# First attention: the output projection in 16-bit halves instead of FP32, and its parts placed in other units

## The diff under test

The attended tokens go first into a small FP32 buffer (`o_raw`, two units deep). ScalarE copies each unit from there to 16 bits (`o` high), and VectorE or GpSimd subtracts to get the low half, four units of a batch each; which four goes by the parity of the batch. `u_out` is split in two halves once, ahead of the batches. The projection becomes three 16-bit products for each head and tile instead of one FP32 product, done in units 5 to 7 (first tile) and 1 to 3 (second tile) in shares of 5, 5 and 6 heads; before, it ran in all eight units. The scales change (`SELECT`, `US`), and the residual multiplies by `OUT_SCALE` as it adds. The normalisation no longer waits for the projection to free `o`, but for the halves of two units earlier. In the diff the first `low_o` is of GpSimd, `high_o` of ScalarE, and what stands between `high_o` and `project_out` of VectorE, first its normalisation and then its own `low_o`, which runs at the end of a unit.

```diff
-HEADS = (0, 4, 7, 10, 16), (0, 4, 8, 12, 16)
+HEADS = (0, 5, 10, 16)
+
+LOW_POOL = (0, 1, 2, 7), (4, 5, 6, 7)
+LOW_DVE = tuple(tuple(k for k in range(8) if k not in units) for units in LOW_POOL)
...
-    o = sb("o", [P, H0, S], FP32)
+    o_raw = sb("o_raw", [P, 2, 512], FP32)
+    o = sb("o", [P, 2, H0, S], F16)
...
-    u_out = sb("u_out", [P, H0, D], FP32)
+    u_out = sb("u_out", [P, 2, H0, D], F16)
...
+    def o_split(engine, b, par, k):
+        for done, units in ((o_low_pool, LOW_POOL[par]), (o_low_dve, LOW_DVE[par])):
+            count = sum(1 for unit in units if unit <= k)
+            if count:
+                engine.wait_ge(done, at(b, 4, count))
...
+        def low_o(b, par, k):
+            if k in LOW_POOL[par]:
+                pool.wait_ge(o_high, at(b, UNITS, k + 1))
+                g.tensor_tensor(o_of(1, k), o_raw_of(k), o_of(0, k), ALU.subtract).then_inc(o_low_pool, 1)
...
                 if is_in(b, 0, B):
                     low(b, u)
+                if u == 0 and is_in(b, 2, B + 2):
+                    low_o(b - 2, n, UNITS - 1)
+                if u and is_in(b, 1, B + 1):
+                    low_o(b - 1, 1 - n, u - 1)
...
+        def high_o(b, k):
+            act.wait_ge(o_ready, at(b, UNITS, k + 1))
+            if k % 4 == 0 and past(b, 1):
+                act.wait_ge(proj_full, at(b, 2, k // 4 - 1))
+            s.activation(o_of(0, k), o_raw_of(k), ACT.Copy).then_inc(o_high, 1)
...
                 if attends:
                     exp_high(b, u)
+                if u == 0 and is_in(b, 2, B + 2):
+                    high_o(b - 2, UNITS - 1)
+                if u and is_in(b, 1, B + 1):
+                    high_o(b - 1, u - 1)
...
             if k % 4 == 0:
                 dve.wait_ge(num_ready, at(b, UNITS, k + 4))
-                if past(b, 1):
-                    dve.wait_ge(proj_full, at(b, 2, k // 4 - 1))
-            c = k // 2
-            d.tensor_tensor(o[:, :, 64 * c:64 * c + 64].rearrange("p h (k s j) -> p k s h j", k=2, s=2)[:, :, k % 2, :, :],
-                            aux[:, :].rearrange("p (k h j) -> p k h j", k=2, h=H0),
-                            num[:, par, 2 * k:2 * k + 2, :].rearrange("p k (h j) -> p k h j", h=H0),
+            if k >= 2:
+                o_split(dve, b, par, k - 2)
+            elif past(b, 1):
+                o_split(dve, b - 1, 1 - par, k + UNITS - 2)
+            d.tensor_tensor(o_raw[:, k % 2, :], aux[:, :], num[:, par, 2 * k:2 * k + 2, :].rearrange("p k q -> p (k q)"),
                             ALU.mult).then_inc(o_ready, 1)
...
+        def low_o(b, par, k):
+            if k in LOW_DVE[par]:
+                dve.wait_ge(o_high, at(b, UNITS, k + 1))
+                d.tensor_tensor(o_of(1, k), o_raw_of(k), o_of(0, k), ALU.subtract).then_inc(o_low_dve, 1)
...
-        def project_out(b, part):
...
+        def project_out(b, par, tile, part):
+            first, end = HEADS[part:part + 2]
+            if part == 0:
+                if tile == 0 and past(b, 1):
+                    pe.wait_ge(x_updated, at(b, 1, 0))
+                if fixed(b) and b == 0:
+                    pe.wait_ge(u_ready, 4)
+                o_split(pe, b, par, 4 * tile + 3)
+            out, tokens = proj[:, P * tile:P * tile + P], slice(P * tile, P * tile + P)
             for h in range(first, end):
-                last = t.matmul(proj[:, P * tile:P * tile + P], o[:, h, P * tile:P * tile + P], u_out[:, h, :],
-                                start=(h == 0), stop=(h == H0 - 1))
+                t.matmul(out, o[:, 0, h, tokens], u_out[:, 0, h, :], start=(h == 0), stop=False)
+                t.matmul(out, o[:, 0, h, tokens], u_out[:, 1, h, :], start=False, stop=False)
+                last = t.matmul(out, o[:, 1, h, tokens], u_out[:, 0, h, :], start=False, stop=(h == H0 - 1))
...
-                if u < 4:
-                    if second:
-                        project_out(b - 2, u + 4)
-                elif u > 4:
-                    if before:
-                        project_out(b - 1, u - 4)
+                if 1 <= u < 4 and second:
+                    project_out(b - 2, n, 1, u - 1)
+                if u > 4 and before:
+                    project_out(b - 1, 1 - n, 0, u - 5)
                 beside(u, 2)
-                if u == 4 and before:
-                    project_out(b - 1, 0)
```

## The program it belongs to

```python
def _L0_attn_ref(hidden_states, w_q, w_k, w_v, w_o):
    B, S, D = hidden_states.shape
    H, Dh = (NUM_HEADS, HEAD_DIM)
    scaling = Dh ** (-0.5)
    q = (hidden_states @ w_q).reshape(B, S, H, Dh)
    k = (hidden_states @ w_k).reshape(B, S, H, Dh)
    v = (hidden_states @ w_v).reshape(B, S, H, Dh)
    mask = dilated_mask(S)
    scores = jnp.einsum('bqhd,bkhd->bhqk', q, k) * scaling + mask[None, None]
    attn = jax.nn.softmax(scores.astype(jnp.float32), axis=-1).astype(q.dtype)
    out = jnp.einsum('bhqk,bkhd->bqhd', attn, v).reshape(B, S, H * Dh)
    return out @ w_o
...
x = x + _L0_attn_ref(_layernorm(x, axis=-1), L0_attn_w_q, L0_attn_w_k, L0_attn_w_v, L0_attn_w_o)
x = x + _L0_ffn_ref(...)
x = x + _L1_attn_ref(...)
x = x + _L1_ffn_ref(...)
```

## Where the time went without the edit

| what | value |
|---|---|
| measured time, median of 3 | 1139.85 us |
| profiled execution, its own time | 1147.9 us |
| its span in the profile | 1146.3 us |
| PE busy | 948.2 us (83%) |
| PEld busy (weight loads, beside PE) | 705.5 us (62%) |
| DVE busy | 824.2 us (72%) |
| ACT busy | 685.5 us (60%) |
| POOL busy | 509.7 us (44%) |
| projection, MATMUL records (two for each FP32 product) | 1024, 139.1 us busy |

### Profiler output for the unedited kernel

One profiled execution on the slowest core, in us unless ns is written; L12 is line 12 of the kernel. 1 busy time (PEld: TensorE's weight loads), 2 busy tenths in 40 slices (PEclk: granted clock), 3 DMA queues, 4 the chain that ended last, 5 costly groups with the idle time before them and its releaser, 6 DMA issues. The chain is left out here.

```text
span 1146.3 us, 26639 instructions
## 1 busy us (share of the span) xinstructions
PE 948.2 (83%) x9152; PEld 705.5 (62%) x9152; DVE 824.2 (72%) x1905; ACT 685.5 (60%) x1320; POOL 509.7 (44%) x650
## 2 busy tenths in 40 slices
PE   4889899998989898985158889893599999998497
PEld 3577787887878787875025666553145555554265
DVE  4676778888888888754237776773588889984495
ACT  3676666666766576650036666662167777777385
POOL 4353354747464555562530011013777777730142
PEclk9799999999999999997569999997579999999799
DMA  8232222212122122201042233101111111110012
GB/s 184 70 90 71 62 68 72 53 44 62 43 54 50 45 47 54 49 17 32 16 136 74 74 105 112 50 29 42 49 48 49 52 51 51 51 38 2 1 28 47
DMA packets 104561, 65.11 MB, mean 57 GB/s; under 512 B 17684, under 2 KB 100085, under 8 KB 104465
## 3 DMA queue, kind: packets, MB, share of 16 engines
q1 hardware_dynamic: 88384, 45.59, 16.2%
q0 software_dynamic: 5760, 13.02, 3.6%
q10 hardware_dynamic: 10320, 5.24, 1.6%
HBM read 29.43 MB, written 18.87 MB: 42 GB/s over the span
## 5 line engine op out<-in xcount | busy, mean ns | idle before, releaser
L438 POOL TENSOR_TENSOR prob_l<-prob,prob_h 128x512 f16<-128x512 f32 x128 | 148.7, 1162 | 196.5 <-ACT prob_h L530 145.3
L1666 ACT ACTIVATE prob<-bank 128x512 f32<-128x512 f32 x256 | 148.3, 610 | 56.4 <-PE bank L1850 56.4
L1749 DVE TENSOR_REDUCE stat<-bank 128x2 f32<-128x512 f32 x256 | 164.1, 684 | 15.2 <-PE bank L1860 13.1
L527 ACT ACTIVATE prob<-bank,mask 128x512 f32<-128x512 f32 x128 | 88.0, 688 | 92.6 <-PE bank L934 89.7
L979 PE MATMUL bank<-u_out,o 128*128 128x128 f32 x1024 | 139.1, 280 | 0.2 <-DVE o L695 0.2
L661 DVE TENSOR_TENSOR q<-bank,q 128x512 f16<-128x512 f32 x128 | 87.8, 687 | 60.3 <-ACT q L518 59.2
L979 PEld LDWEIGHTS bank<-u_out,o 128*128 128x128 f32 x1024 | 127.3, 196 | 1.7 <-DVE o L695 0.4
L934 PE MATMUL bank<-q,xk 128*128 128x256 f16 x768 | 106.1, 275 | 7.9 <-DMA q<-m_neg 7.6
L666 DVE TENSOR_REDUCE stat<-bank 128x4 f32<-128x512 f32 x128 | 86.1, 687 | 19.7 <-PE bank L913 18.4
L1172 POOL DMA_DIRECT2D expert_out<-y x24 | 17.9, 745 | 181.6 <-ACT y L1236 181.6
L951 PE MATMUL bank<-prob_h,comb 128*128 128x256 f16 x512 | 91.1, 273 | 8.6 <-POOL prob_l L438 8.6
(11 more groups left out here) (240 smaller groups left out, 2556.8 us busy)
## 6 DMA issues: line engine op xcount, KB each, us to landing
comb<-xs SPq DMA_DIRECT2D x128, 64.0 KB, 2.1
comb<-rows SPq DMA_DIRECT2D x128, 64.0 KB, 2.3
slots<-zeros ACTq DMA_DIRECT2D x5, 1024.0 KB, 6.0
x_raw<-slots SPq DMA_DIRECT2D x8, 640.0 KB, 5.2
w_raw<-in_w SPq DMA_DIRECT2D x8, 512.0 KB, 3.8
expert_out<-y POOLq DMA_DIRECT2D x16, 256.0 KB, 3.5
rows<-xs SPq DMA_DIRECT2D x64, 32.0 KB
w_raw<-in_w SPq DMA_DIRECT2D x32, 64.0 KB, 3.6
```

The source lines that it names most:

```text
L438: g.tensor_tensor(prob_l[:, u % 2, :], prob[:, u % 2, :], prob_h[:, u % 2, :], ALU.subtract).then_inc(low_ready, 1)
L527: s.activation(prob[:, u % 2, :], scores[u % 2][:, :], ACT.Exp, bias=mask[:, u:u + 1], scale=SM0)
L1666: s.activation(prob[:, h % (2 * PG1), :], scores[n % 3][:, :], ACT.Exp, scale=SM1).then_inc(prob_ready, 1)
L1749: d.tensor_reduce(stat[:, j % 2, h % PG1, h // PG1, :], bank_of("max", j, h)[:, :].rearrange("p (t k) -> p t k", t=2), AX.X, ALU.max).then ...
```

## A guess before measuring

TensorE was taken to bound the first attention, VectorE close behind; of 27 us saved at most, between 5 and 27 us by how far VectorE's share hid, 10 us was taken: 1130 us, range 1112 to 1150.

## Measured

Slower: a run takes 4.8% more time than it did.

The changed kernel took 1199.09 us, the median of 4 runs (1195.4 to 1199.82), against 1141.18 us for the kernel before, the median of 4 runs. The ratio is 1.048 with a 95% interval of 1.0409 to 1.0552: slower by 58 us. The profiled execution has a span of 1198.2 us.

The account below looks back on a forecast made before the run.

Parts of the forecast that it names:

- The price of the 16-bit products: In the projection, per head and tile: three 16-bit products take 0.17 us, against 0.22 us for the FP32 product.
- up to 27 us on the path: First attention's projection: 32 products a batch save 0.052 us each, 1.7 us; 27 us over 16 batches at most.
- TensorE sets the pace: First attention: TensorE has some 29 us of work in a 31.3 us batch; VectorE, with 26, is off the path in most units.
- ScalarE's copies: Eight a batch at 0.60 us, 4.8 us; in units with three query tiles ScalarE's 4.2 us is as long as TensorE's unit.
- the cost of the subtractions: Low halves, per batch: four subtractions on VectorE at 0.68 us (2.7 us), four on GpSimd at 1.16 us (4.6 us).
- the worst case: Units with row maxima: VectorE's 2.7 us exposed, 1.0 us saving kept, 27 us more, 1167 us; slower by over 2%: 0.16.

## Looking back

### Why the prediction was wrong

The prediction said 1130 us, range 1112 to 1150; the time is 1199 us, 58 us more than before. The main cause is the work that the change gave to VectorE and GpSimd, the subtractions for the low halves. Without them, products and copies kept, the kernel took 1149 us; with VectorE's alone 1176, with GpSimd's alone 1164, with both 1199.

- **The price of the 16-bit products was right.** Three take 0.17 us, one FP32 product 0.22, as forecast.
- **That this gives up to 27 us on the path was wrong.** With the products alone, nothing copied or subtracted, the kernel took 1146.3 us, a ratio of 1.0014 (0.9995 to 1.0033) to the kernel before; some 5 us of that are the zeroing of the low half in that run, so 3 us came (13 by the lengths of the middle batches). The saving shows only in every second batch, 1.5 us of its 29.3. In the others it is used up: VectorE is busy 20.9 of 23 us through units 2 to 7 and TensorE 19.1. The step that failed was that TensorE sets the pace and VectorE, at 83 on average, is off the path in most units. In the batches that hold the router's second part it was nearly full, and the kernel before showed it: in one such unit of 6.3 us VectorE was busy 6.0 us and TensorE 3.9. That the new places of the projection's parts took some of the saving was not excluded, as no run changed them alone.
- **ScalarE's copies were not the danger.** The prediction named units in which they might last as long as TensorE's work; with the products and the copies, without subtractions, the kernel took 1149.1 us, 3 us more than with the products alone (11 us by the lengths of the middle batches).
- **The step that missed most is the cost of the subtractions.** The prediction had 2.7 us of VectorE and 4.6 us of GpSimd in a batch, charged all additions together 17 us (27 saved, 10 left), and took 27 us more than before as the worst case. VectorE's four a batch alone cost 27 us (1176.0 against 1149.1), and GpSimd's four, which the prediction counted as free but for a wait, 15 us (1164.4). Both together cost 50 us, and some 55 with the 5 us of zeroing allowed for, which the changed kernel does without.

The cost has four parts. VectorE's time is the largest that was taken out by itself: with each of its subtractions cut to 16 of 512 columns, and all else kept, the changed kernel took 1177 us, 22 us less. Second, what hangs on the order and on GpSimd: TensorE takes its products in program order, and asks in unit 5 for a low half that VectorE makes at the end of a full unit 4. The timeline of the changed kernel in an even batch, TensorE first, then VectorE, then GpSimd:

```profile
385.47 0.27 PE L1012 MATMUL bank<-prob_l,comb 128*128 128x256 f16 x1
388.34 0.23 PE L1040 MATMUL bank<-u_out,o 128*128 128x128 f16 x1 [2.60 <-DVE o L744]
```

```profile
385.46 1.05 DVE L681 TENSOR_SCALAR var_eps<-meanvar 128x2 f32<-128x2 f32 x1
386.42 0.18 DVE L785 TENSOR_SCALAR logits<-bank 128x32 f32<-128x32 f32 x1
386.63 0.19 DVE L788 TENSOR_REDUCE top<-logits 128x4 f32<-128x32 f32 x1
386.85 0.78 DVE L789 TENSOR_TENSOR shifted<-logits,top 128x32 f32<-128x32 f32 x1
387.56 0.72 DVE L744 TENSOR_TENSOR o<-o_raw,o 128x512 f16<-128x512 f32 x1
```

```profile
385.32 1.15 POOL L461 TENSOR_TENSOR prob_l<-prob,prob_h 128x512 f16<-128x512 f32 x1 [1.51 <-ACT prob_h L562]
386.44 1.15 POOL L467 TENSOR_TENSOR o<-o_raw,o 128x512 f16<-128x512 f32 x1
```

TensorE stands for 2.60 us. VectorE comes late because two short instructions, 0.17 and 0.19 us at their shortest, took 1.05 and 0.78: they end at 386.51 and 387.63, when GpSimd's two instructions end (386.47 and 387.59). The second of those is the new subtraction. This is how GpSimd's share costs VectorE time: from 120 us to the end of the stage, VectorE's instructions that ended right behind one of the new GpSimd subtractions took 16.3 us more than their usual length, and 16.1 us with GpSimd's subtractions alone. How the 15 us of GpSimd's share alone divide between such holding and GpSimd's own lateness was not separated.

With the projection of that tile a unit later the kernel took 1191 us: TensorE's wait there was gone, and the wait for VectorE's row maxima had grown from 10 to 24 us. So the order moves the wait; whether it is worth any of the time is open, as the intervals of the two times overlap and the middle batches did not get shorter. Nor does the wait need GpSimd's share: with VectorE's subtractions alone TensorE waited 17.0 us for VectorE's low halves from 160 to 550 us, in the changed kernel 14.6.

Third, loads of code: in three of four later passes of the loop VectorE stood 1.7 to 2.2 us at the start of the body in the changed kernel, 2.5 to 2.6 with its subtractions alone, and the queue that loads instructions carried 56 packets, against 39 to 41 in every kernel without these subtractions. That is some 6 to 8 us. It was read from the traces; no run took the longer code away by itself.

Fourth, the clock. Behind TensorE's wait of 2.60 us above, the granted clock fell to half, 1.2 instead of 2.4 GHz (stretch, its length, TensorE's busy time and instructions, granted clock, DMA share and GB/s):

```profile
389.00:391.50 2.50, 2.50 (x20) 0.50 0.12 30
```

Three products took 0.32 us there instead of 0.17. Over batches 6 to 13 the clock was at this level for 20.4 us, against 3.4 in the kernel before and none without subtractions. Half of the 20.4 us, some 10, is an estimate of the most that it can have cost in these eight batches; no run separated it.

These shares overlap and do not add up exactly: a stall that another engine's lateness hides costs nothing.

### What to carry to other kernels

A mean busy share doesn't say which engine limits a pipeline: cut the stage into its units and look for stretches in which an engine's rows follow each other without idle time, since a second engine at 83% on average can be full where the first is to be relieved. Work moved from TensorE to elementwise engines is to be charged in those stretches at its full length, and, for VectorE beside GpSimd, with what the instructions of one hold up of the other. Then look at what the in-order engine asks for next: a product that needs the last result of a full unit makes all products behind it wait, and asking later moved the wait to the next such product here.

### What the runs showed of the hardware that was not expected

- VectorE instructions of 2 to 32 columns, 0.17 to 0.19 us at their shortest, took 0.78 to 1.23 us while a GpSimd subtraction of 512 columns ran, and ended 0.04 us after it. The Trainium skill's page "SBUF — State Buffer", section "Who interferes with whom", tells of a pair of ports that the two engines share and that one holds for its whole instruction; the ends of these rows agree. The new GpSimd subtractions alone account for some 16 us of such lengthening in the stage.
- With eight more subtractions in the two batches of VectorE's loop, the queue that loads instructions carried 15 packets from 275 to 455 us, where it carried none in the kernel before, and VectorE stood 1.7 to 2.2 us at the start of three of four later passes. That the loads are of VectorE's code is inferred from when they come.
- A wait of TensorE of 2.60 us was followed by a granted clock of 0.50, at which three 16-bit products took 0.32 us instead of 0.17. Over batches 6 to 13 that level held for 20.4 us, against 3.4 before the change.
